# Scales of all steps by broadcast loads, and half of seven output chunks added to x by DMA, in a quantized adapter kernel

**Profile.** How to read it: one execution, slowest core, us unless ns; L and a number is a source line. 1 busy time by engine, 2 the same in 40 slices (tenths; PEclk the granted TensorE clock), 3 DMA queues, 4 the chain that set the end, 5 groups by cost and what they waited for, 6 DMA issues and landing times.

```text
span 91.4 us, 1905 instructions
## 1 busy us (share of the span) xinstructions
PE 78.2 (86%) x779; PEld 37.0 (41%) x779; DVE 76.2 (83%) x131; ACT 58.8 (64%) x48; POOL 4.6 (5%) x11
## 2 busy tenths in 40 slices
PE   5990699795999999999999499999999799998400
PEld 2330697123354444444444244342544355464100
DVE  0064999999999999999969699999999989595850
ACT  0000858279992995637079999999999999901000
POOL 1000139200000000000000000000000000000000
PEclk9999579999999999999999999999999999999975
DMA  0659999999999999999500002808392561947695
GB/s 7 86 224 345 246 428 419 419 423 416 423 423 409 427 427 258 197 229 226 122 4 0 0 11 113 346 0 335 124 396 70 210 249 72 380 183 290 276 402 240
DMA packets 5400, 22.52 MB, mean 246 GB/s; under 512 B 1072, under 2 KB 1328, under 8 KB 3984
## 3 DMA queue, kind: packets, MB, share of 16 engines
q1 hardware_dynamic: 4800, 22.22, 66.9%
q10 hardware_dynamic: 592, 0.18, 0.9%
HBM read 14.01 MB, written 8.39 MB: 245 GB/s over the span
## 4 chain that ended last, share of the span: by engine, by line
PE 57%; DVE 17%; ACT 11%; DMA 6%; issue 3%; ACTq 2%; DVEq 1%
PE ps L514 20%; PE ps L538 12%; PE ps L574 10%; ACT match L266 9%; PE ps L559 8%; DMA ids_sb<-ids 6%; DVE match L400 5%; PE ps L532 5%; DVE x_sb L429 4%; PE ps L551 2%; DVE code L379 2%; ACTq L216 1%; ACT scale_sb L276 1%; DVEq L110 1%; ACTq L284 1%
## 5 line engine op out<-in xcount | busy, mean ns | idle before, releaser
L514 PE MATMUL ps<-match,table 128*32 128x512 bf16 x512 | 31.5, 380 | 3.0 <-ACT match L266 2.3
L266 ACT ACTIVATE match<-code,value,nvalue 128x2048 bf16<-128x2048 uint16 x15 | 31.4, 2094 | 1.7 <-DVE code L379 1.7
L400 DVE TENSOR_SCALAR match<-code,value 128x2048 bf16<-128x2048 uint16 x41 | 30.7, 803 | 0.4
L514 PEld LDWEIGHTS ps<-match,table 128*32 128x32 f16 x512 | 12.6, 96 | 24.4 <-issue 6.4
L429 DVE TENSOR_TENSOR x_sb<-ps,x_sb 128x1024 f32<-128x1024 f32 x16 | 18.8, 1218 | 2.9 <-PE ps L574 2.8
L266 ACT ACTIVATE match<-code,ntop,value 128x2048 bf16<-128x2048 uint16 x8 | 16.8, 2096 | 0.0
L538 PE MATMUL ps<-w_sb,asel 128*128 128x256 f32 x48 | 13.6, 405 | 0.0
L574 PE MATMUL ps<-bxs,m_sb 32*128 32x512 f32 x64 | 10.3, 640 | 0.4 <-ACT m_sb L282 0.4
L538 PEld LDWEIGHTS ps<-w_sb,asel 128*128 128x128 f32 x48 | 8.1, 189 | 5.7 <-issue 4.7
L379 DVE TENSOR_SCALAR code<-words 128x1024 uint16<-128x1024 uint16 x24 | 8.6, 421 | 0.1
L559 PE MATMUL ps<-x_sb,bsel 128*32 128x512 f32 x64 | 8.1, 601 | 0.0
(11 more groups left out here) (51 smaller groups left out, 36.1 us busy)
## 6 DMA issues: line engine op xcount, KB each, us to landing
x_sb<-xT SPq DMA_DIRECT2D x8, 1024.0 KB, 18.1
outT<-x_sb SPq DMA_DIRECT2D x16, 512.0 KB, 2.8
scale_late<-scales SPq DMA_DIRECT2D x4, 512.0 KB, 29.4
words<-packed SPq DMA_DIRECT2D x1, 1024.0 KB, 18.1
words<-packed SPq DMA_DIRECT2D x1, 768.0 KB, 7.8
an_sb<-A SPq DMA_DIRECT2D x1, 512.0 KB, 3.9
bn_sb<-B SPq DMA_DIRECT2D x1, 512.0 KB, 7.2
words<-packed SPq DMA_DIRECT2D x1, 256.0 KB, 5.7
```

The lines of the kernel that those rows point to most:

```text
L266: nc.scalar.activation(match[:, slot, j].rearrange("p n q o -> p (n q o)"), code[:, par, half_of].rearrange("p n q u o -> p (n q u o)"), A ...
L400: nc.vector.tensor_scalar(match[:, step % SLOTS_OF_MATCHES, j].rearrange("p n q o -> p (n q o)"), code[:, par, half_of].rearrange("p n q u ...
L514: last = nc.tensor.matmul(ps[t * KK:(t + 1) * KK, W_BANK[slot], :], table[:, j, k, :], columns, start=(j == ORDER[0] and k == 0), stop=(j ...
```

**Timings so far.**

| what | value |
|---|---|
| time, median of 3 (lowest, highest) | 93.16 us (93.06, 93.33) |
| the profiled execution: time, span | 93.21 us, 91.4 us |
| TensorE busy | 78.2 us, 86% |
| VectorE busy | 76.2 us, 83% |
| ScalarE busy | 58.8 us, 64% |
| HBM read, written | 14.01 MB, 8.39 MB |
| TensorE share of the chain that ended last | 57% |

**Computes.**

```python
Bx  = einsum('bni,bri->bnr', x, B[ids])
h   = einsum('bnr,bor->bno', Bx, A[ids])
idx = stack([weight_packed >> 4, weight_packed & 15], -1).reshape(O, -1)
W   = centroids[idx] * repeat(scales, 64, axis=1)
return x + einsum('bsk,ok->bso', h, W)
```

**Patch.**

- The scales of all 16 steps are broadcast to 128 partitions by five loads of SyncE, placed between the loads of the weights and of x. The 96-row scale path, its matmuls and copies and its splitting on ScalarE and GpSimd are gone.
- ScalarE makes the low matches of all steps (before: from step 1) and the high matches of steps 3, 5, 7, 8, 9, 10, 12 and 14 (before: 8 to 15).
- For chunks 0 to 6 ScalarE copies the first half of the result from PSUM to `y_sb` (the memory of `an_sb` and `bn_sb`), and a DMA issued by GpSimd adds it to x in SBUF. VectorE adds the second half, and both halves of chunk 7.
- ScalarE's copy of `bxs` moves from step 7 to step 9 of its program, and its copies of `m` by two steps.
- One chunk more of x is used in step 1; three matmuls on zeros behind the selection of B are gone; a group of centroids, the ids and the adapter constants are loaded by GpSimd; ScalarE has an early Relu of one column.

```diff
-LOW_ON_ACT = [s for s in range(1, STEPS)]
-HIGH_ON_ACT = [s for s in range(STEPS // 2, STEPS)]
-
-BX_AT = {1: (0,), 2: (1,), 3: (2,), 4: (3, 4), 5: (5, 6), 6: (7,)}
+LOW_ON_ACT = [s for s in range(STEPS)]
+HIGH_ON_ACT = [3, 5, 7, 8, 9, 10, 12, 14]
+
+COPIED = CH - 1
+
+BX_AT = {1: (0, 1), 2: (2,), 3: (3,), 4: (4,), 5: (5,), 6: (6, 7)}
...
-SPREAD = 2 * ST
+SCALE_PIECES = [(0, 2), (2, 4), (4, 8), (8, 12), (12, STEPS)]
...
-KEEP_WARM = 3
...
+        def load_scales(queue, piece):
+
+            u0, u1 = SCALE_PIECES[piece]
+            width = SUB * OQ
+            queue.dma_start(scale_sb[:, u0:u1, :].rearrange("p s n -> p (s n)"),
+                            bass.AP(scales.tensor, u0 * width, [[STEPS * width, 2], [0, P // 2], [1, (u1 - u0) * width]])
+                            ).then_inc(s_sc[piece], 16)
...
-            load_centroids(sp, (0, 1))
+            load_centroids(sp, (0, 1), s_cent)
             sp.dma_start(an_sb[:, :], A).then_inc(s_a, 16)
             load_words(sp, 0)
             sp.dma_start(bn_sb[:, :], Bn).then_inc(s_b, 16)
-            load_scales(sp, (0, 1, 2))
+            load_scales(sp, 0)
             load_words(sp, 1)
-            for c in range(4):
+            load_scales(sp, 1)
+            for c in range(3):
+                load_x(c)
+            load_scales(sp, 2)
+            for c in range(3, 5):
                 load_x(c)
             load_words(sp, 2)
-            for c in range(4, CH):
+            for c in range(5, CH):
                 load_x(c)
-            load_late_scales(sp, 2)
-            load_late_scales(sp, 3)
+            load_scales(sp, 3)
+            load_scales(sp, 4)
             y_out = outT.rearrange("(c q) t -> q c t", q=P)
-            for i in range(2 * CH):
-                c, n = i // 2, i % 2 * HALF
-                sp.wait_ge(s_res, i + 1)
+            def store(c, h):
+                n = h * HALF
                 sp.dma_start(y_out[:, c, n:n + HALF], x_sb[:, c, n:n + HALF]).then_inc(s_out, 16)
+
+            for c in range(COPIED):
+                sp.wait_ge(s_res, c + 1)
+                store(c, 1)
+                sp.wait_ge(s_added[c % 2], 16 * (c // 2 + 1))
+                store(c, 0)
+            for h in range(2):
+                sp.wait_ge(s_res, COPIED + h + 1)
+                store(CH - 1, h)
...
+            def copy_y(c):
+
+                act.wait_ge(s_y, 2 * c + 1)
+                if c >= 2:
+                    act.wait_ge(s_added[c % 2], 16 * (c // 2))
+                nc.scalar.activation(y_sb[c % 2][:, :], ps[:, Y_BANK:Y_BANK + 2, :].rearrange("p b n -> p (b n)"),
+                                     ACT.Copy).then_inc(s_copied, 1)
...
-            load_centroids(act, (2, 3))
-            act.dma_start(ids_sb[:, :], ids.partition_broadcast(P)).then_inc(s_ids, 16)
-            act.dma_start(con[:, C_ADAPTER:NCONST], consts[:, C_ADAPTER:NCONST]).then_inc(s_sides, 16)
...
+            load_centroids(act, (2,), s_cent)
+            act.wait_ge(s_zeros, 1)
+            nc.scalar.activation(early[:, :], zeros[:, 0:1], ACT.Relu)
...
-                if step:
-                    copy_scales(step - 1)
                 if on_act(step, HIGH):
                     compare(step, HIGH)
+                if step == max(BX_AT) + SLOTS_OF_MATCHES:
+                    act.wait_ge(s_own, 1)
+                    act.wait_ge(s_bx, 1)
+                    for b in range(BPG):
+                        nc.scalar.activation(bxs[:, b * SEQ:(b + 1) * SEQ], ps[:, BX_BANK, b * SEQ:(b + 1) * SEQ],
+                                             ACT.Copy, scale=own[:, b:b + 1]).then_inc(s_bxs, 1)
+                if step % ST == SLOTS_OF_MATCHES and step > ST:
+                    copy_m(step // ST - 1)
+                for c in Y_AT.get(step - SLOTS_OF_MATCHES, ()):
+                    copy_y(c)
                 if on_act(step, LOW):
                     compare(step, LOW)
                 if step == 1:
@@ -318,20 +317,18 @@
                     nc.scalar.activation(bsel[:, :, :].rearrange("p c n -> p (c n)"),
                                          ps[:, Y_BANK + 2:Y_BANK + 4, :].rearrange("p b n -> p (b n)"),
                                          ACT.Copy).then_inc(s_bsel, 1)
-                if step == max(BX_AT) + 1:
-                    act.wait_ge(s_own, 1)
-                    act.wait_ge(s_bx, 1)
-                    for b in range(BPG):
-                        nc.scalar.activation(bxs[:, b * SEQ:(b + 1) * SEQ], ps[:, BX_BANK, b * SEQ:(b + 1) * SEQ],
-                                             ACT.Copy, scale=own[:, b:b + 1]).then_inc(s_bxs, 1)
-                if step % ST == 1 and step > ST:
-                    copy_m(step // ST - 1)
+            copy_y(4)
             copy_m(QTS - 1, 0, OH, ST // 2)
+            copy_y(5)
+            copy_y(6)
             copy_m(QTS - 1, OH, OQ)
...
+            load_centroids(pool, (3,), s_cent_last)
+            pool.dma_start(ids_sb[:, :], ids.partition_broadcast(P)).then_inc(s_ids, 16)
+            pool.dma_start(con[:, C_ADAPTER:NCONST], consts[:, C_ADAPTER:NCONST]).then_inc(s_sides, 16)
...
+            for c in range(COPIED):
+                pool.wait_ge(s_x[c], 16)
+                pool.wait_ge(s_copied, c + 1)
+                pool.dma_start(x_sb[:, c, 0:HALF], y_sb[c % 2][:, :], accum_op=ALU.add).then_inc(s_added[c % 2], 16)
...
                 for c in Y_AT.get(step, ()):
-                    for h in range(2):
-                        add_x(c, h)
+                    add_x(c, 1)
...
-                    if g % 2 == 0 and 0 < c < CH - 1:
-                        pe.wait_ge(s_res, 2 * (c - 1) + g // 2 + 1)
+                    if g == 0 and 0 < c < CH - 1:
+                        pe.wait_ge(s_copied, c)
+                    if g == 2 and 0 < c < CH - 1:
+                        pe.wait_ge(s_res, c)
...
-            warm_up(KEEP_WARM)
...
-                if step == 0:
-                    spread_scales(0)
-                else:
+                if step:
                     project(step - 1)
-                if step + 1 < SPREAD:
-                    spread_scales(step + 1)
```

More of the change, by code:

```diff
@@ L55 @@
 OH = OQ // 2
-SPREAD = 2 * ST
+SCALE_PIECES = [(0, 2), (2, 4), (4, 8), (8, 12), (12, STEPS)]
 Y_AT = {8: (0,), 9: (1,), 10: (2,), 11: (3,), 13: (4,), 14: (5,), 15: (6,)}
 WARM_UP = 16
-KEEP_WARM = 3
 XP = 3
 STACKED = QTS - 1
-SR = 2 * STEPS
 SLOTS = P // RANK
@@ L121, in build @@
         w_sb = sb("w_sb", [P, 2, SUB * OQ], F32)
[L122 to L128, removed]
+        scale_sb = sb("scale_sb", [P, STEPS, SUB * OQ], F32)
         an_sb = sb("an_sb", [P, D], F32)
@@ L132, in build @@
         bsel = sb("bsel", [P, CH, BR], F32)
+        y_sb = (an_sb, bn_sb)
         m_sb = sb("m_sb", [P, 2, OQ], F32)
@@ L157, in build @@
         table = sb("table", [P, CPG, PARTS, KK], F16)
+        early = sb("early", [P, 1], F32)
         zeros = sb("zeros", [P, P], BF16)
@@ L167, in build @@
         s_con, s_ids, s_cent, s_b, s_a = sem("consts_in"), sem("ids_in"), sem("cent_in"), sem("b_in"), sem("a_in")
+        s_cent_last = sem("last_group_cent_in")
         s_pk = [sem(f"packed_in{n}") for n in range(3)]
[L169 to L173, removed]
+        s_sc = [sem(f"scales_in{n}") for n in range(len(SCALE_PIECES))]
         s_x = [sem(f"x_in{c}") for c in range(CH)]
@@ L192, in build @@
         s_res = sem("result_ready")
+        s_copied, s_added = sem("results_copied"), [sem(f"copied_results_added{n}") for n in range(2)]
         block = ctx.enter_context(nc.Block())
@@ L209, in load_words, with load_centroids @@
                             .broadcast_to([KK, GROUPS, u1 - u0, WORDS])).then_inc(s_pk[piece], 16)
-        def load_centroids(queue, groups):
+        def load_centroids(queue, groups, done):
             place = lambda c: c // CPG * KK * CPG + c % CPG
@@ L216, in load_centroids @@
                 queue.dma_start(cent_sb[g:P:GROUPS, :].rearrange("p (h l) -> p h l", l=2),
[L217 to L228, removed]
+                                bass.AP(cent.tensor, low, [[CPG, KK], [high - low, 2], [1, 2]])).then_inc(done, 16)
+        def load_scales(queue, piece):
[4 more added lines that the diff above has]
+                            ).then_inc(s_sc[piece], 16)
         @block.sync
@@ L268, in compare @@
                                      bias=plus, scale=times).then_inc(s_act_match, 1)
[L270 to L276, removed]
             def copy_m(qt, first=0, last=OQ, steps=ST):
@@ L282, in copy_m @@
                 nc.scalar.activation(m_sb[:, qt % 2, first:last], ps[:, M_BANK, first:last], ACT.Copy).then_inc(s_mc, 1)
-            act.dma_start(con[:, 0:C_ADAPTER], consts[:, 0:C_ADAPTER].rearrange("(g k) n -> k g n", g=GROUPS)).then_inc(s_con, 16)
-            load_centroids(act, (2, 3))
-            act.dma_start(ids_sb[:, :], ids.partition_broadcast(P)).then_inc(s_ids, 16)
-            act.dma_start(con[:, C_ADAPTER:NCONST], consts[:, C_ADAPTER:NCONST]).then_inc(s_sides, 16)
```

(29 more changed lines are left out.)

**Predicted.** TensorE was taken to bound steps 2 to 6, waiting for ScalarE at two places. 5.5 us gained less 3, plus 1.5, less 0.5 made 3.5 us: 93.2 to 89.7, stated as 89.5 us, range 86.5 to 93.5.

**After the run.** New time over old: 1.823, so slower.

The change makes the kernel 1.82 times slower: 169.92 us (169.63 to 170.35) against 93.22 us for the kernel before, timed beside it (93.06 to 93.33); the ratio is 1.823, with a 95% interval of 1.818 to 1.829. The profiled execution has a span of 167.8 us. One run of a later experiment, 99.22 us, was in a slower state of the chip and is left out of that experiment's time (98.00 us with it), range and ratio.

A forecast was written before the change was run, and what follows sets the result against it.

The forecast's parts named there:

- Some 2 MB more of scales ahead of x, about 10 us at 200 GB/s, taking back some 3 us: Load queue: scales ahead of the last x chunks delay them, so chunks 3 to 7 make TensorE wait; some 3 us lost.
- x7 lands near 44 us: Last chunk of x, behind some 2 MB of scales in the load queue, lands near 44 us.
- Waits in steps 0 to 8 removed, 5.5 us: To step 8's lookup: early low matches 2 us, seven TensorE spreads gone 1.5, ScalarE's bxs bubble and moved high matches 2.
- the 2 us that I took for the copy of bxs and the moved matches: ScalarE's bubble around the bxs copy, and high matches moved into its idle time of steps 3 to 7: 2 us gained.
- Seven adds from VectorE to ScalarE, 1.5 us gained: Steps 8 to 15: VectorE loses seven adds of 1.22 us, ScalarE gains seven copies, three matches fewer; 1.5 us gained.
- Copy, adding DMA and store in a row at the end, 0.5 us lost: Kernel's end: chunk 6 passes copy, adding DMA and store in a row, chunk 7's stores behind it; 0.5 us lost.
- The strongest way to a slower time: Adding DMAs much slower than stores hold back stores, copies and TensorE; with later x loads, 95 us. Chance of slower: 0.18.

**Why the prediction was wrong.**

I forecast 89.5 us, with a sum of 3.5 us gained; it was 169.9 us, against 93.2 before. The main cause is the form of the five new scale loads. Their source pattern has the two halves of the partitions as first dimension, and while such loads ran alone the DMA share was 0.13, about two of 16 engines, at 51 GB/s. With each of them written as two loads of one half each, and nothing else changed, the changed kernel took 107.0 us: 62.9 of the 76.7 us lost. The same form given to half of the scales (2.1 MB) in the kernel before took it from 93.0 to 97.7 us, at a DMA share of 0.14 and 55 GB/s; written with first dimension 4 the share was 0.26 at 91 GB/s, and with 64, as they stand there, it is 0.98 at 211 GB/s.

The Trainium skill, page "DMA: Bandwidth & Descriptors", section "Why a DMA increments its semaphore by 16 and not by 1", states the rule: the number of engines is the largest up to 16 that divides the sizes of the slowest dimension (other than 1) of both patterns. By that rule the new loads get two engines, and the shares of 0.14 and 0.26 in these traces agree.

**"Some 2 MB more of scales ahead of x, about 10 us at 200 GB/s, taking back some 3 us": this is the step that failed.** I took the rate from the broadcast loads of before, which are one load for each half with 64 as first dimension, and gave it to loads that are written otherwise. The bytes were right and the rate was off by a factor of four. The price is not the wait for the scales alone: x and the last weights stand behind them in SyncE's queue. The form, which I had put at nothing, cost 62.9 us. In the changed kernel TensorE waited 40.9 us for x and VectorE 29.8 us for scales (21.1 and 8.7).

**"x7 lands near 44 us": also too early with all 16 engines.** With the loads as two, TensorE could go on with the last chunk of x, x7, only at 50.1 us, and without the adding DMAs at 49.4. In that last kernel TensorE waits 6.8 us for x (before: none) where I had taken 3:

```profile
PE ps L523 <- DMA x_sb<-xT: 6.8, 4, 2.5
```

Why x7 lands over 5 us later than by my rate of 200 GB/s stays open.

**"Waits in steps 0 to 8 removed, 5.5 us": partly seen, none of it kept.** The lookups of steps 0 and 1 ended at 16.07 us instead of 22.15, a gain of 6 us where I had 2. TensorE then only waited longer for x. With the loads as two and all adds on VectorE, the kernel took 97.7 us, 4.7 us above the kernel before. Its product of x and B ended 4.2 us later than before, and from there to the last matmul it took 39.8 us against 39.6, so the 2 us that I took for the copy of bxs and the moved matches don't show. That these 4.7 us are the larger broadcast traffic ahead of x is argued from its waits; no run isolates it.

**"Seven adds from VectorE to ScalarE, 1.5 us gained": about right as far as it went.** With the loads as two, output chunk 4 was made 1.7 us earlier than in the same kernel with all adds on VectorE; by the last matmul this lead was gone.

**"Copy, adding DMA and store in a row at the end, 0.5 us lost": the size was wrong, and with it the sign of the whole move.** Between these same two kernels it was 107.0 us against 97.7, so the adding path costs 9.3 us net. An adding DMA of 0.5 MB took a median of 8.2 us from issue to landing from one of its two buffers, and stores beside it took 6.0 us instead of 2.8. The packets of the seven adding DMAs took as much time as all 16 engines have in some 19 us of the 104.0 us span. The copy of chunk 6 had to wait for the adding DMA of chunk 4 that reads the same buffer (7.87 us in the chain), and behind it stood one more adding DMA and, in SyncE's order, the last stores, whose last one started 5.8 us later (98.4 against 92.6): 13.4 us from the last matmul to the end of the span, instead of 5.6. How much of this is the order of the stores and how much the full engines, no run separates. In the kernel with slow loads the same path cost about 19 us (169.9 against 150.8).

The strongest way to a slower time that I named, slow adding DMAs with later loads of x, gave 95 us. Both parts of it came true, but without the form of the loads, which I had not looked at, they make 107 us and not 170.

**What to carry to other kernels.**

Read the first dimension of a load's source pattern before giving it a rate: a load that merges two halves into one instruction can have fewer issues and a fraction of the speed. In a profile, a DMA share near 1/8 or 1/4 that stays flat while an engine waits for a load (0.13 and 0.26 here) is a sign that few DMA engines work. An add that a DMA makes isn't free because no compute engine makes it: it takes time on the DMA engines next to the stores, and near the end of a kernel its latency (a median of 8.2 us here) stands between a result and its store, and before every store that the program puts behind it.

**What the runs showed of the hardware.**

- A broadcast load's DMA share followed the size of its first source dimension: 2 gave 0.14 at 55 GB/s, 4 gave 0.26 at 91 GB/s, 64 gave 0.98 at 211 GB/s.
- With all engines busy the scale broadcast moved 211 GB/s at a share of 0.98, where the loads of x moved about 420 GB/s. Counting engines by the share, each of two moved 27.5 GB/s (55/2), each of four 22.8 (91/4) and each of 16 13.2 (211/16). What limits it wasn't tried.
- The packets of seven adding DMAs of 0.5 MB from SBUF to SBUF took, with 0.07 MB of small loads, 19.4% of the 16 engines' span of 104.0 us, and these DMAs kept the DMA engines at a share of 1.05 with 299 GB/s moved beside the stores (79 to 92 us); without them, a share of 0.59 went with 234 GB/s.
- Where TensorE had idled from 62 to 75 us behind late loads, the granted clock was 0.50.
